# 16-head attention: the causal mask laid down first in each PSUM bank, and the scores accumulated on it

### What is the reference?

```python
Qt = jnp.einsum('bqhf,hfg->bqhg', Q, W_cross)
scores_cross = jnp.einsum('bqhd,bkhd->bhqk', Qt, K)
...
scores_conv = jnp.einsum('bqhf,bkhf->bhqk', Q, K_mixed)
gt = jax.nn.sigmoid(gate).reshape(1, H, 1, 1)
scores = (gt * scores_cross + (1.0 - gt) * scores_conv) * hd ** (-0.5)
causal = jnp.tril(jnp.ones((s, s), dtype=bool))
scores = jnp.where(causal[None, None], scores, -jnp.inf)
attn = jax.nn.softmax(scores, axis=-1)
out = jnp.einsum('bhqk,bkhd->bqhd', attn, V).reshape(b, s, H * hd)
```

### What was edited?

In the diagonal units the mask is written first, with `start=True`: one product for each of the unit's two banks, whose right-hand side is the 128x128 table repeated n times (stride 0) and whose output is n column ranges of the bank, `pitch` columns apart. The scores are then added with `start=False`; columns that the mask left out get the scores alone. Within a unit the mask now stands ahead of the waits for the stacked operands and behind `take`. The order of the units and their banks are as before.

```diff
@@ -778,28 +778,28 @@
                     biased(ps, "bv")
                     full(by_token_block(ps, A(AXT), wt("Wv")))
 
-                def masked(outs, mask):
-
-                    for out in outs:
-                        ins = mm(out, identb, bconst(mask), start=False, stop=True)
-                    return ins
+                def masked(ps, n, pitch, first, mask):
+
+                    for e in range(2):
+                        to = ps[:, e * 512:e * 512 + n * pitch].rearrange("p (a k) -> p a k", a=n)[:, :, first:first + 128]
+                        mm(to, identb, bconst(mask).unsqueeze(1).to_broadcast([P, n, 128]), start=True, stop=True, skip_group_check=True)
 
                 def row_scores(j, i):
 
                     prepared("fetched", "bcst")
+                    q0, keys, n = block(j) * 128, (block(j) + 1) * 128, together(block(j))
+                    ps = take("row_scores", j, i, freed_by=[at("row_max", j, i)], banks=2)
+                    masked(ps, n, keys, q0, "causal")
                     pe.wait_ge(*fetched("ones_q"))
                     pe.wait_ge(*fetched("ones_k"))
                     pe.wait_ge(*landed("stacked", 4))
                     if half[0]:
                         pe.wait_ge(sem("stacked0"), 16 * 4)
-                    q0, keys = block(j) * 128, (block(j) + 1) * 128
-                    ps = take("row_scores", j, i, freed_by=[at("row_max", j, i)], banks=2)
-                    for a in range(together(block(j))):
-                        p = i * together(block(j)) + a
+                    for a in range(n):
                         for e in range(2):
                             b = e * 512 + a * keys
-                            mm(ps[:, b:b + keys], query_stack[:, p, e, q0:keys], key_stack[:, p, 0:keys], start=True, stop=False)
-                        ins = masked([ps[:, e * 512 + a * keys + q0:e * 512 + (a + 1) * keys] for e in range(2)], "causal")
+                            ins = mm(ps[:, b:b + keys], query_stack[:, i * n + a, e, q0:keys], key_stack[:, i * n + a, 0:keys],
+                                     start=False, stop=True, skip_group_check=True)
                     full(ins)
 
                 def max_turn():
@@ -813,20 +813,20 @@
                 def pair_scores(g, jk):
 
                     prepared("fetched", "bcst")
-                    pe.wait_ge(*fetched("ones_q"))
-                    pe.wait_ge(*fetched("ones_k"))
-                    pe.wait_ge(*landed("maxima_stacked", 2))
                     w = queries_of(jk)
                     q1 = (half[0] + 1) * HALF
                     ps = take("pair_scores", g, jk, freed_by=[at("exps", g, jk)], banks=2)
                     diagonal = jk >= NJ * half[0]
+                    if diagonal:
+                        masked(ps, 2, w, 0, "causal_T")
+                    pe.wait_ge(*fetched("ones_q"))
+                    pe.wait_ge(*fetched("ones_k"))
+                    pe.wait_ge(*landed("maxima_stacked", 2))
                     for a in range(2):
                         for e in range(2):
                             b = e * 512 + a * w
                             ins = mm(ps[:, b:b + w], key_stack[:, 2 * g + a, jk * 128:(jk + 1) * 128], query_stack[:, 2 * g + a, e, q1 - w:q1],
-                                     start=True, stop=not diagonal)
-                        if diagonal:
-                            ins = masked([ps[:, e * 512 + a * w:e * 512 + a * w + 128] for e in range(2)], "causal_T")
+                                     start=not diagonal, stop=True, skip_group_check=True)
                     full(ins)
 
                 def head_values(g, jk):
```

### What does the profiler show before the change?

How to read it: one execution, slowest core, us unless ns; L and a number is a source line. 1 busy time by engine, 2 the same in 40 slices (tenths; PEclk the granted TensorE clock), 3 DMA queues, 4 the chain that set the end, 5 groups by cost and what they waited for, 6 DMA issues and landing times.

```text
span 261.2 us, 4817 instructions; the slowest of 8 cores (256.3 to 261.2 us)
## 1 busy us (share of the span) xinstructions
PE 209.2 (80%) x1796; PEld 147.7 (57%) x1796; DVE 164.5 (63%) x362; ACT 173.3 (66%) x438; POOL 87.0 (33%) x109
## 2 busy tenths in 40 slices
PE   0653979986786734878978999999999989999982
PEld 0431847865665523735545456558777565788761
DVE  2789999965262524969940473477425988834454
ACT  2597975645856953003358898898692987986790
POOL 9657897894000000000000066038100484830000
PEclk9985599999977995879999999999999999999996
DMA  6996000000000059610000000005000010110001
GB/s 130 255 362 235 1 4 0 0 0 3 0 1 0 1 162 202 106 20 5 0 10 0 3 0 3 0 24 118 8 3 0 20 43 0 43 45 3 0 0 41
DMA packets 9831, 12.08 MB, mean 46 GB/s; under 512 B 1025, under 2 KB 8266, under 8 KB 9674
## 3 DMA queue, kind: packets, MB, share of 16 engines
q1 hardware_dynamic: 9808, 11.78, 17.4%
HBM read 8.02 MB, written 1.88 MB: 38 GB/s over the span
## 4 chain that ended last, share of the span: by engine, by line
PE 47%; DVE 21%; ACT 16%; DMA 7%; issue 5%; SPq 2%; POOL 0%; DVEq 0%; POOLq 0%
PE psum L558 9%; PE psum L877 6%; DVE neg_max L1243 5%; DVE area L1151 4%; PE psum L881 3%; PE psum L972 3%; PE psum L843 3%; ACT L1370 2%; PE psum L947 2%; PE psum L660 2%; PE psum L826 2%; PE psum L934 2%; DMA query_stack<-split_scratch 2%; DMA wts<-in_wts 2%; PE psum L913 2%
## 5 line engine op out<-in xcount | busy, mean ns | idle before, releaser
L558 PE MATMUL psum<-cst,area 128*128 128x128 f32 x198 | 30.3, 283 | 8.9 <-ACT area L1433 5.8
L558 PEld LDWEIGHTS psum<-cst,area 128*128 128x128 f32 x198 | 22.5, 144 | 17.0 <-ACT area L1433 6.5
L1577 ACT ACTIVATE area<-psum 128x1024 f32<-128x1024 f32 (+1 forms) x24 | 20.8, 879 | 14.2 <-PE psum L784 11.2
L1793 POOL TENSOR_TENSOR x_res<-x_res,mv 128x256 f32<-128x256 f32 x2 | 1.2, 612 | 82.5 <-ACT y_res L1433 82.5
L1243 DVE TENSOR_REDUCE neg_max<-psum 128x2 f32<-128x1024 f32 (+3 forms) x22 | 23.3, 1122 | 5.9 <-PE psum L784 5.7
L1828 POOL TENSOR_TENSOR area<-area 128x512 f32<-128x512 f32 x8 | 10.2, 1274 | 46.2 <-DVE area L1291 46.2
L1818 POOL TENSOR_TENSOR area<-area 128x512 f32<-128x512 f32 x16 | 20.3, 1286 | 8.3 <-DVE area L1151 4.0
L801 PE MATMUL psum<-key_stack,query_stack 128*128 128x128 bf16 (+3 forms) x64 | 16.4, 354 | 7.2 <-issue 3.6
L1370 ACT ACT_TABLE_LOAD x15 | 19.2, 1283 | 1.0 <-PEq L2026 0.7
L1634 ACT ACTIVATE area<-psum,lmax 128x128 f32<-128x128 f32 x64 | 17.7, 386 | 2.9 <-DVE lmax L1303 2.9
L784 PE MATMUL psum<-bcst 128*128 128x128 bf16 x128 | 18.7, 237 | 0.0
(11 more groups left out here) (258 smaller groups left out, 557.4 us busy)
## 6 DMA issues: line engine op xcount, KB each, us to landing
wts<-in_wts SPq DMA_DIRECT2D x1, 3114.0 KB, 19.0
l_vals_moved<-l_vals SPq DMA_DIRECT2D x14, 130.0 KB, 2.3
staged_tab<-in_tab SPq DMA_DIRECT2D x1, 768.0 KB, 7.8
split_scratch<-area SPq DMA_DIRECT2D x4, 192.0 KB, 2.6
key_stack<-split_scratch SPq DMA_DIRECT2D x4, 192.0 KB, 3.6
query_stack<-split_scratch SPq DMA_DIRECT2D x4, 192.0 KB, 4.8
staged_ints<-in_ints SPq DMA_DIRECT2D x1, 576.0 KB, 9.6
split_scratch<-area SPq DMA_DIRECT2D x4, 128.0 KB, 2.4
```

Of the source, the lines that this page charges most:

```text
L558: ins = nc.tensor.transpose(ps[:, j * 128:(j + 1) * 128], src[:, j * 128:(j + 1) * 128], ident)
L1577: fn(head_probs(g, jk).rearrange("p i e n -> p e i n"), ps, ACT.Exp).then_inc(sem("exps"), 1)
```

### How long did it take before?

| what | before |
|---|---|
| median of 3 runs | 263.87 us (263.85 to 264.06) |
| the profiled execution: its time | 263.28 us |
| its span on the slowest core (core 1) | 261.2 us |
| spans of the 8 cores | 256.3 to 261.2 us |
| PE busy | 209.2 us (80%), 1796 products |
| VectorE busy | 164.5 us (63%) |
| ScalarE busy | 173.3 us (66%) |
| chain that ended last, by engine | PE 47%, DVE 21%, ACT 16%, DMA 7%, issue 5% |

### Did it help?

The kernel needs nearly the same time, 0.45% less.

| what | before | after |
|---|---|---|
| median of 20 runs each | 264.08 us | 263.09 us |
| ratio, with its 95% interval | | 0.9955 (0.9937 to 0.9973) |
| spans of the 8 cores, profiled execution | 256.3 to 261.2 us | 255.2 to 261.2 us |
| products on TensorE | 1796 | 1744 |
| PE busy, slowest core | 209.2 us | 209.8 us |

The change makes the kernel faster by 0.45% (0.27 to 0.63%), about 1.2 us (0.7 to 1.7 us); the two medians lie 0.99 us apart. The ratio is of the fast executions alone: two of the kernel before took over 283 us. The slowest core of the profiled executions shows none of the gain: both kernels have one core at 261.2 us, so its place has to be read by stages and over all cores.

A forecast was written before the change was run, and what follows sets the result against it. It took the stacked operands' landing, VectorE's row maxima and TensorE (about 142 to 160 us) to bound the kernel in turn. Early masks save 0.11 + 0.24 = 0.35 us off 263.87, so 263.5 us, range 262.8 to 264.4 us.

The forecast's parts named there:

- faster by over 0.2%: Whole kernel: the outcome class of a gain above 0.2%, chance 0.35; within 0.2% had 0.47, slower 0.18.
- The 52 products fewer are worth nothing: TensorE's mask products, 128 turned into 76: columns stay the same and already set the pace, so the saving is nothing.
- Four masks leave the path in the first pair scores: Second half's first pair scores, after the maxima land: four mask products, 0.11 and 0.13 us, leave the path; 0.24 us.
- Two masks leave the path in the second half's first row scores: Second half's first row scores, after the operands land: two mask products, together 0.11 us, leave the path.
- VectorE's maxima and the stretch that TensorE bounds give nothing: VectorE's 14.08 us of maxima and TensorE's stretch, about 142 to 160 us: no mask is hidden there, so no gain.
- The clock as the strongest way to a slower kernel: TensorE-bound part: 3 us more at half clock cost about 1.5 us, giving 265.4 us; chance of slower 0.18.

### Why the prediction held in time and direction, and where its sum was wrong

The forecast was 263.5 us in a range of 262.8 to 264.4 us; the kernel takes 263.09 us, and the ratio of 0.9955 (0.9937 to 0.9973) is a gain of 1.2 us where 0.35 us was forecast. The direction and the range held; two of the terms did not, and the largest part of the gain was in none of them. That the time still fell into the range is in part luck. The forecast also gave the class that came, faster by over 0.2%, a chance of 0.35, less than the 0.47 for a time within 0.2%.

**The main cause.** 0.68 us of the gain come from an instruction load that no longer falls on a DMA of the critical path. The DMA view has a queue of kind "instruction" with packets of 16,384 bytes: the kernel before has 14 on a core, and those between 116 and 159 us come 232 to 259 TensorE products and weight loads apart (200 to 278 in the kernel after, from 119 to 164 us). That they are loads of TensorE's instructions is read from this spacing, and from their moving when products are added or taken out. One of them started 0.19 to 0.57 us after the maxima were ready to be written to DRAM, on every core, and the 24 KB write took 2.2 to 3.0 us. After the change 52 products and their weight loads are gone from the stream, the load comes 4.7 to 5.4 us after that point, the write takes 1.4 us, and from the last maxima to the first exponentials it is 5.67 us instead of 6.35 us (mean of 8 cores in one execution of each kernel). The Trainium skill ("Runtime: NRT & Kernel Launch", section "Instruction fetch mechanics") says that instructions are refilled in 16 KiB blocks of 256 and that crossing a block boundary is "mostly hidden". The trace agrees with the block's size (16,384 bytes) and about with the 256 (232 to 259), and with "mostly hidden" for TensorE itself: with the load 2.2 to 3.6 us after the maxima were ready, in the midst of that stretch, it took 5.67 and 5.68 us. Here it is another queue's DMA that pays.

What shows it: with the new number of products and the mask last, this stretch took 5.66 us on average. With 12 products fewer in block 0 alone, 25 to 30 us ahead, and the kernel before otherwise, it took 5.68 us. With the mask first but one product a block, so the old number, the load fell on the write on five cores, which took 6.02 to 6.67 us, and missed it on three, which took 5.68 us. With 40 idle products of 16 columns added to the kernel after, some 20 us ahead, the load was back on the write on five cores (5.90 to 6.38 us) and not on three (5.67 us). Two attempts to move it did not reach the place: 32 idle products in the kernel after left the write at 1.4 us, 16 in the kernel before left it slow. In the 64 core traces (8 cores of the two kernels and these six variants) the write took 2.2 to 3.1 us in all 26 where the load started 0.15 to 1.09 us after the maxima were ready, and 1.4 us in the other 38, even between cores of one execution. How the load delays the write inside the DMA engines was not measured. Nor do the totals give the price of the load by themselves: the 12 products fewer took 2.0 us (1.2 to 2.8) off the whole kernel, of which the profiled executions account for 0.55 us from the landed operands on.

Point by point:

- *The 52 products fewer are worth nothing, since masks already run at the pace of their columns.* The pace was right: two masks of 256 columns take 0.22 us, four of 128 took 0.11 and 0.13 us. The step that failed is the conclusion. TensorE's columns gain nothing by fewer products, but fewer instructions move every later instruction load, and that was the largest term, 0.68 us, missing from the sum.
- *Four masks leave the path in the first pair scores, 0.24 us.* Wrong, it is 0. Once the write is quick, the operands land 3.5 to 3.6 us after the maxima are ready to be written, and TensorE reaches the unit at 4.05 us, behind its first-half work. The masks then run at 4.05 to 4.27 us and delay the scores by as much as they would have behind them: 5.67 us with the mask first, 5.66 us with it last. Only while the load delays the operands is there a wait to hide them in: on the five cores with the mask first and the load on the write, from the issue of the read-back to the first exponentials it is 2.80 us, and 2.86 us on the five with 40 idle products, in the kernel before 3.00 us.
- *Two masks leave the path in the second half's first row scores, 0.11 us.* Right in kind, too small. From the landed operands to the first reduction it is 0.66 us on average over the four kernels with the mask first, 0.97 us over the four with it last: 0.31 us. (From the first to the second reduction the kernel after is quicker than the one before, 1.30 against 1.46 us, but over the four and four it is 1.50 against 1.53 us, so that is not counted.) The mask products alone are 0.11 us. The rest is VectorE: on cores whose operands land early it is still busy with the first half's maxima. Before, on core 0 (VectorE, start us, us, idle before in brackets):

```profile
104.79 7.03 DVE L1243 TENSOR_REDUCE neg_max<-psum 128x8 f32<-128x1024 f32 x6 [3.84 <-PE psum L784]
...
112.62 4.95 DVE L1243 TENSOR_REDUCE neg_max<-psum 128x2 f32<-128x1024 f32 x5
```

  The operands had landed at 110.97 us, and the reduction began 1.65 us later. After, on core 0, they landed at 108.65 us and it began at 109.20:

```profile
102.50 5.90 DVE L1243 TENSOR_REDUCE neg_max<-psum 128x4 f32<-128x1024 f32 x5
...
109.20 4.15 DVE L1243 TENSOR_REDUCE neg_max<-psum 128x2 f32<-128x1024 f32 x4
```

  In the first half's first unit the mask, two products of 512 columns, now runs while TensorE waits for that half's operands (core 0 after, start us, us):

```profile
96.06 1.06 PE L785 MATMUL psum<-bcst 128*128 128x512 bf16 x2
100.30 0.89 PE L801 MATMUL psum<-key_stack,query_stack 128*128 128x128 bf16 x8 [3.18 <-DMA query_stack<-split_scratch]
```

  So those maxima are done sooner: from the first half's first scores to the last step of its maxima it is 8.8 us on average over the four kernels with the mask first and 9.9 us over the four with it last. When the second half's operands land, VectorE is still at a reduction of the first half on 1 core of 32 with the mask first, and on 12 of 32 with it last. The forecast left out what the first half's earlier end does for VectorE. That this is the whole rest of 0.2 us is argued from the traces, not isolated.
- *VectorE's maxima and the stretch that TensorE bounds give nothing.* Right: 14.07 us on end against 14.08 us, and 123.38 us against 123.37 us from the first exponentials to the end.
- *The clock as the strongest way to a slower kernel.* It did not come with the change. After the operands land the granted clock falls from 1.00 to 0.50 (2.4 to 1.2 GHz) about 1 us into the work in both kernels. It did come on one core of a variant (the kernel before with 16 idle products): TensorE was 0.44 busy from 137 to 138 us, the clock then fell from 1.00 to 0.50, and the stretch to the first exponentials took 7.04 us, against 6.41 us on average on the other seven.

The sum put right: 0.68 us for the load and about 0.3 us for the early masks, 1.0 us, inside the measured 0.7 to 1.7 us. The 0.3 us rest on the stages alone: with the same 52 products fewer and the mask left last, the total fell just as far (ratio 0.9953, 0.9922 to 0.9983).

### What carries over to other kernels?

Before costing a change that adds or removes instructions, look in the DMA view for the packets of the instruction queue and for which small DMA of the critical path they stand beside: here one 16 KB packet cost a 24 KB write 0.8 to 1.6 us, and 12 products fewer some 25 us ahead took it away. A mask or a constant put ahead of a wait pays only where that wait still ends last; work out where the engine itself arrives, not only when the operand lands.

### What did the runs show of the hardware that was not expected?

- A DMA of 24 KB to DRAM took 1.4 us without and 2.2 to 3.1 us with an instruction load of 16 KB (0.9 to 1.5 us by its packet) that started 0.15 to 1.09 us after the end of the copy that the write waits for. With the nearest load at 1.27 us or later it took 1.4 us.
- The place of a load does not move smoothly with the number of instructions ahead of it: 64 instructions more brought it from 5 us to 2.2 to 3.6 us, 16 more to 0.22 to 1.30 us, and in the kernel before 32 more left it at 0.15 to 0.61 us. It seems to hang on the waits ahead of it in TensorE's stream (an inference; no run tested it by itself).
- A strided product of a repeated 128-column table, 512 columns in all, stepped like any other of its columns: two of 256 took 0.22 us beside 0.22 us for two score products of 256.
